# A two-layer block on one core: the first layer as one pipeline over four chunks of tokens, instead of attention first and its mixture of experts behind it

**Trace summary.** One profiled execution on the slowest core, in us unless ns is written; L12 is line 12 of the kernel. 1 busy time (PEld: TensorE's weight loads), 2 busy tenths in 40 slices (PEclk: granted clock), 3 DMA queues, 4 the chain that ended last, 5 costly groups with the idle time before them and its releaser, 6 DMA issues.

```text
span 719.8 us, 9546 instructions
## 1 busy us (share of the span) xinstructions
PE 573.4 (80%) x3172; PEld 341.6 (47%) x3172; DVE 425.5 (59%) x1018; ACT 291.8 (41%) x614; POOL 174.1 (24%) x186
## 2 busy tenths in 40 slices
PE   4436877868876889999999999986863499999990
PEld 2202443433343324444444444444753289989980
DVE  4956788794328475868436666676585145444443
ACT  2503565565434754353445224233531044444430
POOL 3292000010040390000660000002057613333330
PEclk9955697797577999999999999999885579999995
DMA  8598930000088000000000000041001379999966
GB/s 256 143 187 176 183 39 2 2 2 2 1 287 295 0 1 0 0 1 0 0 1 0 0 1 0 1 129 1 1 23 49 93 214 317 310 302 291 324 203 183
DMA packets 53241, 72.38 MB, mean 101 GB/s; under 512 B 11244, under 2 KB 41268, under 8 KB 52772
## 3 DMA queue, kind: packets, MB, share of 16 engines
q1 hardware_dynamic: 50200, 66.81, 33.1%
q0 software_dynamic: 2272, 4.69, 1.8%
q10 hardware_dynamic: 720, 0.27, 0.2%
HBM read 59.59 MB, written 22.08 MB: 113 GB/s over the span
## 4 chain that ended last, share of the span: by engine, by line
PE 52%; DVE 17%; DMA 10%; issue 5%; ACT 5%; SPq 4%; POOL 4%; another core or an unknown queue 2%; ACTq 0%; POOLq 0%; DVEq 0%
PE psum L1412 18%; PE psum L1295 5%; DVE negmax L856 4%; DMA sorted_y<-yb,xb 4%; PE psum L1282 3%; PE psum L1587 3%; DMA wb<-in_wall_dram 3%; POOL hidden L604 3%; PE psum L1401 3%; PE psum L1403 2%; PE psum L1409 2%; DMA ks<-stacked 2%; ACT probs L661 2%; PE psum L1410 1%
## 5 line engine op out<-in xcount | busy, mean ns | idle before, releaser
L1412 PE MATMUL psum<-hidden,ew 128*128 128x512 f32 x320 | 143.8, 592 | 0.0
L661 ACT ACTIVATE probs<-psum 128x512 f32<-128x512 f32 x128 | 70.3, 595 | 61.7 <-PE psum L1282 61.0
L856 DVE TENSOR_REDUCE negmax<-psum 128x4 f32<-128x1024 f32 x64 | 76.5, 1217 | 31.4 <-PE psum L1259 31.3
L1412 PEld LDWEIGHTS psum<-hidden,ew 128*128 128x128 f32 x320 | 60.8, 190 | 69.8 <-issue 68.7
L1587 PE MATMUL psum<-xbT,wb 128*128 128x128 f32 x624 | 79.5, 282 | 4.7 <-DMA wb<-in_wall_dram 4.3
L1217 DVE SCALAR_TENSOR_TENSOR gated<-psum,wb,silu_g 128x128 f32<-128x128 f32 x156 | 43.9, 344 | 65.4 <-ACT silu_g L792 61.3
L1587 PEld LDWEIGHTS psum<-xbT,wb 128*128 128x128 f32 x624 | 74.7, 196 | 7.2 <-DMA wb<-in_wall_dram 7.2
L604 POOL TENSOR_TENSOR hidden<-unmasked,chosen 128x512 f32<-128x512 f32 x32 | 48.7, 1541 | 112.6 <-ACT unmasked L697 111.6
L792 ACT ACTIVATE silu_g<-psum,wb 128x128 f32<-128x128 f32 x156 | 44.6, 369 | 64.3 <-PE psum L1587 50.1
L1282 PE MATMUL psum<-qs,ks 50*128 50x256 bf16 x256 | 52.3, 325 | 17.6 <-ACT probs L661 14.5
L1259 PE MATMUL psum<-ks,qs 48*128 48x256 bf16 x256 | 45.0, 338 | 26.1 <-DMA ks<-stacked 14.2
(11 more groups left out here) (221 smaller groups left out, 888.3 us busy)
## 6 DMA issues: line engine op xcount, KB each, us to landing
wb<-in_wall_dram SPq DMA_DIRECT2D x39, 516.0 KB
wb<-in_wall_dram SPq DMA_DIRECT2D x39, 256.0 KB
sorted_x<-in_slots_dram SPq DMA_DIRECT2D x1, 9815.0 KB, 33.3
stacked<-parts SPq DMA_DIRECT2D x8, 384.0 KB, 5.0
qs<-stacked SPq DMA_DIRECT2D x8, 384.0 KB, 7.3
ks<-stacked SPq DMA_DIRECT2D x8, 384.0 KB, 9.1
xb<-sorted_x SPq DMA_DIRECT2D x39, 65.0 KB, 3.5
ctxT<-in_ctxT_dram SPq DMA_DIRECT2D x2, 1024.0 KB, 6.1
```

The lines of the kernel that those rows point to most:

```text
L661: nc.scalar.activation(probs[:, g % 2, h % 4, :, :], s2[n % 2].rearrange("p (k q) -> p k q", k=2), ACT.Exp, scale=float(HD) ** -0.5).then_ ...
L856: nc.vector.tensor_reduce(negmax[:, p].rearrange("p h q -> p (h q)"), psum[:, i:i + 2, :].rearrange("p h (q k) -> p (h q) k", q=2), AX.X, ...
L1412: last = nc.tensor.matmul(dst, ew2[:, j, cols], hidden[:, k - 1, j, c, :], start=False, stop=(j == 3))
```

**Starting point.**

- time, median of 3 runs: 715.71 us (714.73 to 722.87)
- profiled execution: 721.64 us, span 719.8 us
- TensorE busy: 573.4 us (80% of the span)
- VectorE busy: 425.5 us (59%)
- ScalarE busy: 291.8 us (41%)
- GpSimd busy: 174.1 us (24%)
- mean granted TensorE clock: 0.871
- chain that ended last: PE 52%, DVE 17%, DMA 10% of the span

**Reference program.**

```
x = x + tanh(g_xattn[0]) * xattn0(layernorm(x), ctx, ctx)      # 16 heads of 8 features
x = x + tanh(g_ffn[0])   * ffn0(layernorm(x))
x = x + tanh(g_xattn[1]) * xattn1(layernorm(x), ctx)
x = x + tanh(g_ffn[1])   * ffn1(layernorm(x))                  # 2 of 8 experts, 512 wide

def ffn0(xf):
    logits = gelu(xf @ router_w1 + router_b1) @ router_w2 + router_b2
    topk_p, topk_i = top_k(softmax(logits), 2);  topk_p /= sum(topk_p)
    v, integrated = 0, xf
    for _ in range(2):
        c = concat([integrated, v])
        ctrl_sh = gelu(c @ shared_w1 + b) @ shared_w2 + b
        ctrl_e  = [gelu(c @ w1[e] + b1[e]) @ w2[e] + b2[e] for the 2 chosen e]
        # each ctrl is split in a, b, g; of each:
        v_next = sigmoid(a) * v - softplus(b) * (integrated - mu)
        x_next = integrated + 0.1 * sigmoid(g) * v_next
        # shared and chosen results are weighed and summed to x_next, v_next
        halt = sigmoid(gelu(integrated @ halt_w1 + b) @ halt_w2 + b)
        integrated += halt * (x_next - integrated);  v += halt * (v_next - v)
    refined = gelu(integrated @ refine_w1 + b) @ refine_w2 + b
    return xf + integration_weight * refined
```

**Change tried.** Attention and mixture share one loop over steps. A step is one head of one batch (16 steps to a batch) while the attention lasts. Chunk c of the mixture begins when its own two batches are through: its table of steps `AT` starts at step 32(c + 1) and runs over 57 steps, so two chunks are under way at a time, and the last 57 of 185 steps lie behind the attention. Refining and second norm of a chunk stand at its steps 52 to 56.

The banks of PSUM are dealt out anew. Scores by query have one pair of banks (0 and 1) in place of two pairs, except for a second pair (5 and 6) in the first 32 uses; the weighed values have one bank (4) in place of two; every product of the mixture, and the projections of batches 2 to 7, take turns in banks 5, 6 and 7. The mixture's intermediate tiles hold one or two chunks in place of four.

Some arithmetic is moved: each sigmoid is written with a Tanh, the softplus is max(z, 0) + ln(1 + exp(-|z|)) with three ScalarE instructions (Abs, Exp, Ln) where there were two and a capping on VectorE, and all eight copies of the choice masks of a chunk are on ScalarE where VectorE had half. The loads for the second layer wait for the end of the attention, no longer for the last gate of the mixture.

```diff
+WAVE = BC * H
+SINGLE = 4 * PAIRS
+PROJECT_AFTER = 5
+AT = {
+    "columns": (10,), "router": (11,), "logits": (12,), "routeT": (15,), "chosen": (16, 16, 16, 17, 17, 17, 18, 18), "weight": (19, 19),
+    "hidden": 5 * (20,) + 5 * (34,), "soft": (22, 23, 25, 37, 38, 40), "gate": (27, 27, 28, 30, 42, 42, 43, 45, 46, 47, 49),
+    "up": (52, 52), "refined": (53,), "columns2": (56,)}
+LAST = 57
+def wave(n):
+    return [(c, n - WAVE * (c + 1)) for c in range(NC) if 0 <= n - WAVE * (c + 1) < LAST]
...
-        s1 = [(0, 1), (2, 3)]
-        s2 = [bank[4], bank[5]]
-        o = [bank[6], bank[7]]
+        s2 = [bank[2], bank[3]]
+        o = bank[4]
...
+        def net_bank(name, c, i=0):
+            return bank[5 + use_of[name, c, i] % 3]
...
+        def last_read(name, c, i=0):
+            n = use_of[name, c, i]
...
+            before_it, d, j = uses[n - 3]
+            return read_by[before_it], len(AT.get(before_it, (0,))) * d + j + 1
...
-            sp.wait_ge(gate_psum, gate_use(1, NC))
+            sp.wait_ge(pv_done, GROUPS * B)
+            sp.wait_ge(s2_ready, len(slots))
             sp.dma_start(ctxT2[:], a["ctxT"]).then_inc(ctx2_in, 16)
...
+            def softplus(c, i):
+                m, k = 2 * c + i // 3, i % 3
+                if m:
+                    act.wait_ge(state_ready, m)
+                act.wait_ge(soft_psum, 3 * m + k + 1)
+                t = soft[:, k, :]
+                steps.then(nc.scalar.activation(t, net_bank("soft", c, i), ACT.Abs, bias=sb2[:, 1:2] if k == 0 else 0.0))
+                steps.wait()
+                steps.then(nc.scalar.activation(t, t, ACT.Exp, scale=-1.0))
+                steps.wait()
+                nc.scalar.activation(t, t, ACT.Ln, bias=1.0).then_inc(ln_done, 1)
...
             def scores_by_query(b, p):
                 n = PAIRS * b + p
                 if n >= 2:
-                    pe.wait_ge(max_done, n - 1)
+                    pe.wait_ge(max_done, n - 1 if n <= SINGLE else n)
+                i = 5 if n < SINGLE and n % 2 else 0
...
+            def gate_part(c, i):
+                pe.wait_ge(*last_read("gate", c, i))
+                dst = net_bank("gate", c, i)
+                if i in (0, 4):
+                    last = nc.tensor.matmul(dst, hw2[:], shared_h[:], start=True, stop=True)
+                elif i < 8:
+                    last = controller(dst, (i - 1) % 4, 2, c)
+                else:
+                    last = controller(dst, i - 8, 0, c)
+                last.then_inc(gate_psum, 1)
...
+            for n in range(WAVE * NC + LAST):
+                b, h = n // H, n % H
+                if b < B:
                     scores_by_key(b, h)
                     if h in MAXIMA_AFTER and b + 1 < B:
                         transpose_maxima(b + 1, MAXIMA_AFTER.index(h))
...
+                for c, r in wave(n):
+                    for i in parts_at("columns", r):
+                        columns(c)
...
+                    for i in parts_at("hidden", r):
+                        hidden_unit(c, i)
+                    for i in parts_at("soft", r):
+                        soft_part(c, i)
+                    for i in parts_at("gate", r):
+                        gate_part(c, i)
+                    for i in parts_at("up", r):
+                        refine_up(c, i)
+                    for i in parts_at("refined", r):
+                        refine_down(c)
+                    for i in parts_at("columns2", r):
+                        columns2(c)
```

More of the change, by code:

```diff
@@ L261, in flamingo @@
         ctx_in = sem("ctx_in")
-        stats_ready = sem("stats_ready")
-        rstd_ready = sem("rstd_ready")
+        stats_ready = [sem(f"stats_ready{i}") for i in range(3)]
+        rstd_ready = [sem(f"rstd_ready{i}") for i in range(3)]
         tg_ready = sem("tg_ready")
@@ L266, in flamingo @@
         xb_ready = sem("xb_ready")
-        xn_ready = sem("xn_ready")
+        xn_ready = [sem(f"xn_ready{i}") for i in range(3)]
         xT_psum = sem("xT_psum")
@@ L345, in flamingo @@
         table_ready = sem("table_ready")
-        rows_out = [sem(f"rows_out{c}") for c in range(NC)]
+        rows_out = sem("rows_out")
         gap2_ready = sem("gap2_ready")
@@ L486, in _ @@
             load_weights(0)
-            for c in range(NC):
-                sp.wait_ge(rows_out[c], 16 * GR)
+            sp.wait_ge(rows_out, 16 * GR * NC)
             for j in range(W_BUFS + AHEAD):
@@ L519, in rstd_of_chunk @@
                 steps.wait()
[L520 to L530, removed]
+                nc.gpsimd.tensor_tensor(r, r, minus_half[:, 0:TC], ALU.pow).then_inc(rstd_ready[norm % 3], 1)
+            for c in range(NC):
+                rstd_of_chunk(0, c)
             steps.then(nc.gpsimd.memset(v_aug[:], 0.0))
@@ new lines, in _ @@
+            fill_values(0)
+            fill_values(1)
+            add_output_bias()
+            scale_weights()
+            for c in range(NC):
+                pool.wait_ge(stacked_out[c], 96)
+            nc.gpsimd.memset(route[:], 0.0).then_inc(route_zero, 1)
+            for n in range(WAVE * NC + LAST):
+                b, h = n // H, n % H
+                if h == 2 and 0 < b < B - 1:
+                    fill_values(b + 1)
+                for c, r in wave(n):
+                    if r == 7:
+                        rstd_of_chunk(1, c)
+                    if r == 12:
+                        add_base(c)
+                    if r == 20:
+                        mask_second(c, 0)
+                    if r == 34:
+                        mask_second(c, 1)
+                    if r == 54:
+                        rstd_of_chunk(2, c)
@@ L739, in _, with exps @@
-            for c in range(NC):
-                act.wait_ge(xT_psum, 2 * NC + c + 1)
-                nc.scalar.copy(xT[:, chunk(c)], bank[4 + c][:]).then_inc(xT_ready, 1)
+                if b:
+                    act.wait_ge(max_rows_in[half], 64 * b)
+                nc.scalar.copy(maxT[:, half, :], s2[n % 2].bitcast(BF16)[0:16, 0:S]).then_inc(exp_done, 1)
+            def exps(b, h):
+                n, g = slot_of["head", b, h], GROUPS * b + h // 4
+                act.wait_ge(s2_ready, n + 1)
+                if h % 4 == 0 and g >= 2:
+                    act.wait_ge(pv_done, g - 1)
+                nc.scalar.activation(probs[:, g % 2, h % 4, :, :], s2[n % 2].rearrange("p (k q) -> p k q", k=2), ACT.Exp,
+                                     scale=float(HD) ** -0.5).then_inc(exp_done, 1)
@@ new lines, in copy_columns, with router_gelu @@
+            def copy_columns(c):
+                if c == 0:
+                    act.wait_ge(weights_in, 16 * N_WEIGHTS)
+                    for d in range(NC):
+                        act.wait_ge(stacked_out[d], 96)
+                act.wait_ge(columns_psum, c + 1)
+                nc.scalar.copy(nx[:, c % 2, :], net_bank("columns", c)).then_inc(columns_in, 1)
+            def router_gelu(c):
+                act.wait_ge(router_psum, c + 1)
+                nc.scalar.activation(router_h, net_bank("router", c)[0:32, :], ACT.Gelu, bias=rb1[:, 0:1]).then_inc(router_h_ready, 1)
@@ new lines, in _ @@
+            copy_maxima(0, 1)
+            for n in range(WAVE * NC + LAST):
+                b, h = n // H, n % H
+                if b < B:
+                    exps(b, h)
+                    if h in MAXIMA_AFTER and b + 1 < B:
+                        copy_maxima(b + 1, MAXIMA_AFTER.index(h))
+                for c, r in wave(n):
+                    for i in parts_at("columns", r):
+                        copy_columns(c)
+                    for i in parts_at("router", r):
+                        router_gelu(c)
+                    if r == 13:
+                        exp_gap(c)
+                    for i in parts_at("routeT", r):
+                        cast_routes(c)
+                    for i in parts_at("chosen", r):
+                        keep_choice(c, i)
+                    for i in parts_at("weight", r):
+                        keep_weight(c, i)
+                    for i in parts_at("hidden", r):
+                        gelu(c, i)
+                    for i in parts_at("soft", r):
+                        softplus(c, i)
+                    for i in parts_at("gate", r):
+                        tanhs(c, i)
+                    for i in parts_at("up", r):
+                        refine_gelu(c, i)
+                    for i in parts_at("columns2", r):
+                        copy_columns2(c)
@@ new lines, in copy_routes, with mask_first @@
+            def copy_routes(c):
+                dve.wait_ge(routeT_psum, c + 1)
+                nc.vector.tensor_copy(routeT32, net_bank("routeT", c)).then_inc(routeT32_ready, 1)
+            def mask_first(c, it):
+                m = 2 * c + it
+                dve.wait_ge(chosen_ready, 8 * (c + 1))
+                for j in range(4):
+                    dve.wait_ge(gelu_done, 5 * m + j + 1)
```

(142 more changed lines are left out.)

854 lines of the change are left out of this document (380 added, 474 removed).

**After the run.** Slower: a run takes 6.8% more time than it did.

The changed kernel takes 765.5 us (median of 10 runs, 762.42 to 768.78), the kernel before in the same comparison 715.96 us: a ratio of 1.068, with a 95% interval of 1.0645 to 1.0714. It is slower by 49 us.

A forecast was written before the change was run, and what follows sets the result against it. The prediction took TensorE to bound the first layer behind the attention, with 94 us at most to win from idle time and low clock; less 15, 35 and 20 us, that left 24 us and a forecast of 690 us, range 660 to 722.

The forecast's parts named there:

- TensorE bounds the first layer, and idle time and a low clock leave 94 us to win at most: First layer: TensorE idle for 58 us, low clock costing about 28 and 8 us, so at most 94 us to win.
- the sum: Whole kernel: 94 us to win at most less 70 us not coming leaves 24 us; forecast 690 us.
- The first two batches have no chunk beside them and keep a quarter of the attention's loss, 15 us: First two of eight attention batches: without a chunk beside them, they keep about a quarter of 59 us, 15 us.
- VectorE and ScalarE, busy for 70 to 75% each, make 35 us of stalls where chunks run: First-layer pipeline: both engines at some 70 to 75%, in program order with three shared banks, cause 35 us of stalls.
- The last chunk's second step, refining and norm run alone: 20 us of idle TensorE: End of the first layer: these run alone as a chain through GELU, masks, softplus, tanh and norm, idling TensorE 20 us.
- The three terms: Losses kept in the first layer: first two batches 15 us, stalls 35 us, last chunk's end running alone 20 us.
- The other side: Attention scores: VectorE late to each of the last 32 maxima, some 2 us each, makes 735 us; slower: chance 0.12.

**Why the prediction was wrong.**

The main cause of the 49 us is that TensorE, taking its instructions in program order with two chunks under way at most, stands still at the end of most steps of a chunk (5 of 8, up to 5.1 us) until VectorE has moved the state, and then runs at half clock. With these hand-offs taken away (second step and refining reading unmoved columns and constants, as many matmuls as before) the changed kernel took 736.75 us in place of 765.5 us; some 27 us of that are the edit's, since 3 us came from a higher clock in a stretch that it does not touch. A second cause is the switching of ScalarE's function table: with one table for the whole mixture the kernel took 750.13 us, and with both taken away 728.23 us, 1.0% above the kernel before. A third is the wait for the normalised values that comes early because they have a single bank: with the projection and the next weighing two heads later the kernel took 757.31 us, 8 us less, of which some 5 us are clear of the clock's own changes.

Point by point, where "lost" is TensorE's idle time in a stretch of the first layer plus its busy time multiplied by one less the mean granted clock:

- *TensorE bounds the first layer, and idle time and a low clock leave 94 us to win at most.* Right as a reading of the kernel before: 95 us were lost there from 54 to 501.9 us. It was wrong to take most of it as there to be won. In the changed kernel 131 us are lost: idle time rose from 58 to 84 us, and what the lowered clock costs, of which the sum meant to win most, from 37 to 47 us.
- *The first two batches have no chunk beside them and keep a quarter of the attention's loss, 15 us.* Mis-sized: 23.5 us. They had lost 21.3 us before, at a mean clock of 0.63, so a quarter of the whole attention's loss was too little from the start.
- *VectorE and ScalarE, busy for 70 to 75% each, make 35 us of stalls where chunks run.* This is the step that failed. From the third batch to the last chunk's second step 83 us are lost (52 us idle, 31 us clock), and the two engines were busy for 55 and 50% of the first layer, so they were far from that full. Three parts: the third batch, with one chunk's routing beside it, loses 17.9 us where it had lost 3.6 us; from the fourth batch to the end of the attention 47 us are lost, where the same five batches had lost 31.5 us, so laying the mixture beside them covered nothing on balance; then, with two chunks and no attention, 18.2 us. What the runs gave back there, each by itself: 13 us without the hand-offs, 13 us without table switches, and in the third batch 6 us with the later wait, some of them clock. The rest of the 83 us was not taken apart.
- *The last chunk's second step, refining and norm run alone: 20 us of idle TensorE.* Nearly right: these 63 us have 18.0 us of idle time. Left out were 6 us for the half clock behind the waits. Without the hand-offs the stretch took 49 us. So the prediction saw the hand-offs at the end, where nothing else was left to run, and ahead of it sized the stalls by how full the engines are, not by the hand-offs that two chunks do not cover.
- *The sum, 94 less 70 leaves 24 us, a forecast of 690 us.* The three terms, 15, 35 and 20 us, measure 23.5, 83 and 24 us. So 95 us of lost time became 131 us, where 70 us were forecast. 13 us more are matmuls that keep TensorE busy for longer, with the clock taken out. With the mixture moved behind the attention this is 3 us, so most of it comes with laying the two side by side; why stays open.
- *The other side: with one pair of banks the maxima come late, 735 us.* Right in direction, wrong in place. The wait for the maxima is 8.6 us after 7.8 us. In the kernel before, the banks alone made 747.64 us of 720.92 us, mostly by the one bank of weighed values and the clock; what the single pair for the scores costs beside the mixture was not run by itself.

What the overlap itself is worth was measured too, in one run: with the mixture moved behind the attention again, all else as changed, the kernel took 827.84 us. So the overlap wins some 60 us. It pays for that with a mixture that takes 389 us by itself in place of 309 us, and an attention that ends 28 us later.

**What to carry to other kernels.**

Before a stage that runs wide over several chunks is cut into a narrow pipeline, count what its width covers: hand-offs from TensorE to another engine and back left it idle for 3 us in 209 us with four chunks in one stage, and cost up to 5 us each with one. Smaller buffers are the price of such a pipeline, not a detail of it: here they bound the overlap to two chunks, and single banks alone made the kernel with the wide mixture 27 us slower. Count a wait of several us at its length plus the half clock behind it, count it wherever the next work in program order hangs on it and not only at the end, and do not book idle time of one stage as room for another whose own work waits in the same program order.

**What the runs showed of the hardware.**

- A wait of 4.7 us on a TensorE that had been fully busy was followed by 3.4 us at a granted clock of 0.50, a pair of float32 matmuls of 512 columns taking 1.66 us in place of 0.86 us. At the end of the first layer TensorE was idle from 530.5 to 535.4 us and then ran at 0.50 up to 543.8 us, with 0.8 us idle in between: 16 instructions of refining took 3.77 us, where the kernel before needed 2.05 us.
- A clock lowered in the attention need not come from long waits: with the single banks alone no wait of a matmul was above 2.6 us from the third batch on, and the mean granted clock over these 126 us was 0.66.
- A table load took 1283 ns, and the next activation started right behind it. The Trainium skill, "ScalarE: Activation LUTs", section "What ACT_TABLE_LOAD costs", has the same 1283 ns and adds a drain of about as long to each switch; the traces here show no such time before or behind a load (an activation ended at 192.34 us, the load ran from 192.37 us for 1.28 us, the next activation started at 193.66 us), so a switch is counted at 1.3 us.
